# Last masks of an attention on another engine, and a reordered slot calculation

## The diff under test

The masks of group 31 are made by VectorE behind its threshold and signalled on a semaphore of their own; GpSimd skips them. `route_slots` computes the part that needs only the expert number before it waits for the places, and the steps that only the gather addresses (`back_idx`) need stand in `route_back`, behind the chunk's stores. A chunk's calculation has nine steps with a semaphore increment of `slot_step` in place of eight.

```diff
@@ -145,7 +145,7 @@
         logits = sb("logits", [P, TILES, EXPERTS])
         rt = sb("rt", [P, 4, TILES, EXPERTS])
         mask_b = sb("mask_b", [P, TILES, EXPERTS], BF16)
-        rs = sb("rs", [P, 9, TILES])
+        rs = sb("rs", [P, 10, TILES])
         slot_idx = sb("slot_idx", [P, TILES], U32)
         back_idx = sb("back_idx", [P, TILES], U32)
         xg = sb("xg", [CAPH, 2, XB * 2, DM])
@@ -180,7 +180,7 @@
         last_step = [sem(f"last_step{j}") for j in range(JH)]
         third_read, last_done = sem("third_read"), sem("last_done")
         thr_step, thr_done = sem("thr_step"), sem("thr_done")
-        masked = sem("masked")
+        masked, masked_last = sem("masked"), sem("masked_last")
         max_done = sem("max_done")
         pk_step, pk_done, peaks_T, pkT_saved = pair("pk_step"), pair("pk_done"), pair("peaks_T"), pair("pkT_saved")
         st_done = pair("st_done")
@@ -275,7 +275,7 @@
         PARTS1_AT = {(c - 1) * ITERS // CHUNKS + 2 + n: (2 * c + n // PARTS, n % PARTS) for c in range(1, CHUNKS) for n in range(2 * PARTS)}
         BIAS_AT = {8: 0, 16: 1, 24: 2, 25: 3}
         SETUP = 10
-        ROUTE, SLOT = 8, 8
+        ROUTE, SLOT = 8, 9
         LOADS = [(0, 1), (1, 1)] + [(it, 2) for it in range(2, ITERS, 2)]
         LOAD_DMAS = 4
         LOAD_OF = {it: n for n, (it, size) in enumerate(LOADS)}
@@ -502,22 +502,31 @@
             def route_slots(c):
 
                 cs = slice(c * CH, (c + 1) * CH)
-                who, place, keep, slot, tmp = (rs[:, i, cs] for i in (1, 4, 5, 6, 7))
+                who, place, keep, slot, tmp, base = (rs[:, i, cs] for i in (1, 4, 5, 6, 7, 9))
+                pool.wait_ge(rstep, ROUTE * c + 5)
+                nc.gpsimd.tensor_scalar(slot, who, -float(CAP), float(EXPERTS * CAP - 1), ALU.mult, ALU.add).then_inc(slot_step, 1)
+                pool.wait_ge(slot_step, SLOT * c + 1)
+                nc.gpsimd.tensor_tensor(base, slot, spill[:, cs], ALU.subtract).then_inc(slot_step, 1)
                 pool.wait_ge(rstep, ROUTE * (c + 1))
                 nc.gpsimd.tensor_scalar(keep, place, float(CAP), None, ALU.is_le).then_inc(slot_step, 1)
-                nc.gpsimd.tensor_scalar(tmp, who, -float(CAP), float(EXPERTS * CAP - 1), ALU.mult, ALU.add).then_inc(slot_step, 1)
                 pool.wait_ge(slot_step, SLOT * c + 2)
-                nc.gpsimd.tensor_tensor(slot, tmp, place, ALU.add).then_inc(slot_step, 1)
-                pool.wait_ge(slot_step, SLOT * c + 3)
-                nc.gpsimd.tensor_tensor(tmp, slot, spill[:, cs], ALU.subtract).then_inc(slot_step, 1)
+                nc.gpsimd.tensor_tensor(tmp, base, place, ALU.add).then_inc(slot_step, 1)
                 pool.wait_ge(slot_step, SLOT * c + 4)
                 nc.gpsimd.tensor_tensor(tmp, tmp, keep, ALU.mult).then_inc(slot_step, 1)
+                pool.wait_ge(slot_step, SLOT * c + 5)
+                nc.gpsimd.tensor_tensor(tmp, tmp, spill[:, cs], ALU.add).then_inc(slot_step, 1)
+                pool.wait_ge(slot_step, SLOT * c + 6)
+                nc.gpsimd.tensor_copy(slot_idx[:, cs], tmp).then_inc(slots_ready, 1)
+
+            def route_back(c):
+
+                cs = slice(c * CH, (c + 1) * CH)
+                place, keep, slot = (rs[:, i, cs] for i in (4, 5, 6))
+                nc.gpsimd.tensor_tensor(slot, slot, place, ALU.add).then_inc(slot_step, 1)
+                pool.wait_ge(slot_step, SLOT * c + 7)
                 nc.gpsimd.tensor_tensor(slot, slot, keep, ALU.mult).then_inc(slot_step, 1)
-                pool.wait_ge(slot_step, SLOT * c + 6)
-                nc.gpsimd.tensor_tensor(tmp, tmp, spill[:, cs], ALU.add).then_inc(slot_step, 1)
+                pool.wait_ge(slot_step, SLOT * c + 8)
                 nc.gpsimd.tensor_copy(back_idx[:, cs], slot).then_inc(slot_step, 1)
-                pool.wait_ge(slot_step, SLOT * c + 7)
-                nc.gpsimd.tensor_copy(slot_idx[:, cs], tmp).then_inc(slots_ready, 1)
 
             def scatter(c):
 
@@ -534,7 +543,8 @@
                     s, k = back(h, p, 2), back(h, p, 1)
                     if live(s[0]):
                         for j in range(JH):
-                            masks(*s, j)
+                            if 2 * s[0] + s[1] < ITERS - 1:
+                                masks(*s, j)
                     if live(k[0]):
                         split_peaks(0, *k)
                     if live(s[0]):
@@ -547,6 +557,7 @@
                     if it - 6 in OUT_AT:
                         route_slots(OUT_AT[it - 6])
                         scatter(OUT_AT[it - 6])
+                        route_back(OUT_AT[it - 6])
                     if it < CHUNKS:
                         add_bias(0, it, bo_b[0])
                     if it in PARTS_AT and PARTS_AT[it][1] < PARTS - 1:
@@ -587,6 +598,7 @@
             rstd(1, CHUNKS - 1)
             route_slots(CHUNKS - 1)
             scatter(CHUNKS - 1)
+            route_back(CHUNKS - 1)
             for r in range(RING):
                 pool.wait_ge(ey_done, r + 1)
                 pool.dma_start(w1_ring[:, r], w1[RING + r]).then_inc(w_again[r], 16)
@@ -1038,7 +1050,10 @@
                     mm = nc.tensor.matmul(out[:, kt * SEQ:(kt + 1) * SEQ], k[:, kt * P:(kt + 1) * P], q,
                                           start=(L == 1), stop=(L == 1), skip_group_check=True)
                 if L == 0:
-                    pe.wait_ge(masked, n + 1)
+                    if 2 * h + p == ITERS - 1:
+                        pe.wait_ge(masked_last, j + 1)
+                    else:
+                        pe.wait_ge(masked, n + 1)
                     for kt in range(KT):
                         for qt in range(KT):
                             mm = nc.tensor.matmul(out[:, kt * SEQ + qt * P:kt * SEQ + (qt + 1) * P], drop[:, j, qt, kt * P:(kt + 1) * P], neg_b[:],
@@ -1438,10 +1453,21 @@
                     if count:
                         choose(*k)
 
+                def last_masks(h, p):
+                    dve.wait_ge(thr_done, ITERS)
+                    for j in range(JH):
+                        dve.wait_ge(st_done[0], JH * (ITERS - 2) + j + 1)
+                        for qt in range(KT):
+                            u = KT * j + qt
+                            ins = nc.vector.tensor_scalar(drop[:, j, qt, :], s_sb[:, p, u, :], thr[:, p, u:u + 1], None, ALU.is_lt)
+                        ins.then_inc(masked_last, 1)
+
                 def step(h, p):
                     it = 2 * h + p
                     for j in range(JH):
                         lists0(h, p, j)
+                        if j == 3 and it == ITERS:
+                            last_masks(*back(h, p, 1))
                         if j == 3 and it in OUT_AT:
                             add_attention(0, OUT_AT[it])
                         if j == 3 and it == OUT_LAG:
@@ -1578,7 +1604,7 @@
             dve.wait_ge(rstep, ROUTE * CHUNKS + 1)
             nc.vector.reciprocal(prob, esum).then_inc(rstep, 1)
             dve.wait_ge(rstep, ROUTE * CHUNKS + 2)
-            dve.wait_ge(slot_step, SLOT * (CHUNKS - 1) + 1)
+            dve.wait_ge(slot_step, SLOT * (CHUNKS - 1) + 3)
             nc.vector.tensor_tensor(weight, prob, keep, ALU.mult).then_inc(rstep, 1)
             dve.wait_ge(rstep, ROUTE * CHUNKS + 3)
 
```

## The computation

```python
# x: (8, 256, 128), 16 heads of 8
scores = einsum('bhqd,bhkd->bhqk', Q, K) / sqrt(D)
thresh = top_k(scores, 27)[0][..., -1:]
scores = where(scores < thresh, -inf, scores)
attn = softmax(scores)
...
expert_idx = argmax(softmax(tokens @ gate_w.T))
mask = one_hot(expert_idx, 16)
locations = cumsum(mask, axis=0) - 1
mask = mask * (locations < 160)
# tokens that fit go to row `location` of their expert
h = relu(dispatch @ w1)
ans = combine_weights @ (h @ w2)
```

## The kernel as it stood

| | |
|---|---|
| median of 3 executions | 918.23 us |
| profiled execution, its time | 920.91 us |
| its span | 919.1 us |
| mean granted TensorE clock | 0.909 |
| busy PE / DVE / ACT / POOL | 72% / 79% / 63% / 47% |
| chain that ended last, share of DVE / PE / ACT / POOL | 41% / 22% / 11% / 8% |
| `drop` masks on POOL (L467) | 256 instructions, 230.6 us, 920 ns each |

### Profiler output for the unedited kernel

The page is one execution under the profiler, slowest core; times in us unless marked ns, Lnnn a source line. Parts: engine busy times, 40 slices in busy tenths (PEclk is TensorE's granted clock), DMA queues, the critical chain, the costliest instruction groups (busy, mean ns, idle before and its releaser), DMA issues.

```text
span 919.1 us, 16528 instructions
## 1 busy us (share of the span) xinstructions
PE 660.5 (72%) x4761; PEld 390.3 (42%) x4808; DVE 726.9 (79%) x2431; ACT 583.0 (63%) x1693; POOL 431.8 (47%) x739
## 2 busy tenths in 40 slices
PE   6567777778687777777777877289174877778777
PEld 3233434344344344343434433189142444444445
DVE  6599999999999999999999994226376677777552
ACT  5577878888688787787877773022042677676521
POOL 3255647464474673645665457331657333332130
PEclk9799998999899998899998988589686899999989
DMA  2234010010010100100020011064112222221001
GB/s 80 74 105 120 25 37 21 16 42 15 18 40 14 44 26 26 32 14 27 15 59 24 24 47 52 17 168 120 45 29 70 81 87 85 79 85 53 2 12 34
DMA packets 44644, 45.11 MB, mean 49 GB/s; under 512 B 4580, under 2 KB 34276, under 8 KB 44556
## 3 DMA queue, kind: packets, MB, share of 16 engines
q1 hardware_dynamic: 42252, 37.77, 13.2%
q0 software_dynamic: 2304, 6.29, 2.4%
HBM read 33.04 MB, written 11.01 MB: 48 GB/s over the span
## 4 chain that ended last, share of the span: by engine, by line
DVE 41%; PE 22%; issue 11%; ACT 11%; POOL 8%; DMA 6%; SPq 1%; DVEq 0%; ACTq 0%; POOLq 0%
DVE rest L1315 8%; DVE top L1310 7%; DVE top L1296 6%; DVE top L1303 6%; ACT sign L701 6%; DVE top L1321 5%; PE ps L1072 3%; DMA ring<-parts_d 2%; PE ps L1194 2%; PE ps L1038 2%; PE ps L1203 2%; DMA parts_d<-hT 2%; PE ps L999 2%; PE ps L947 2%; POOL xn_all L601 2%
## 5 line engine op out<-in xcount | busy, mean ns | idle before, releaser
L467 POOL TENSOR_SCALAR drop<-s_sb,thr 128x256 bf16<-128x256 f32 x256 | 230.6, 920 | 164.7 <-DVE thr L1370 164.6
L701 ACT ACTIVATE sign<-s_sb,top 128x256 bf16<-128x256 f32 x512 | 253.2, 496 | 43.2 <-DVE top L1296 41.2
L999 PE MATMUL ps<-sign,far_b 128*128 128x512 bf16 x209 | 86.0, 412 | 87.4 <-DVE top L1321 68.5
L1000 PE MATMUL ps<-ones_b,low_b 128*128 128x512 bf16 x256 | 103.1, 403 | 17.2 <-ACT sign L701 15.1
L1296 DVE MAX8 top<-s_sb 128x8 f32<-128x256 f32 x256 | 95.0, 412 | 16.8 <-ACT s_sb L711 16.5
L1315 DVE MATCH_REPLACE8 rest<-top,ps 128x256 f32<-128x256 f32 x256 | 104.4, 413 | 0.0
L1004 PE MATMUL ps<-ring 128*128 128x256 bf16 x512 | 102.8, 284 | 0.0
L1038 PE MATMUL ps<-ring 128*128 128x256 bf16 x512 | 97.0, 287 | 6.0 <-ACT e_sb L679 3.5
L1321 DVE MAX8 top<-rest 128x8 f32<-128x256 f32 x256 | 98.0, 414 | 0.0
L1310 DVE MAX8 top<-ps 128x8 f32<-128x256 f32 x256 | 96.0, 416 | 2.2 <-PE ps L1004 2.2
L1303 DVE MAX8 top<-ps 128x8 f32<-128x256 f32 x256 | 94.9, 412 | 2.1 <-PE ps L1004 2.1
(11 more groups left out here) (163 smaller groups left out, 1254.3 us busy)
## 6 DMA issues: line engine op xcount, KB each, us to landing
parts_d<-hT SPq DMA_DIRECT2D x96, 64.0 KB, 2.6
ring<-parts_d SPq DMA_DIRECT2D x102, 48.0 KB
ring<-parts_d SPq DMA_DIRECT2D x34, 144.0 KB
ring<-parts_d SPq DMA_DIRECT2D x45, 96.0 KB
ring<-parts_d SPq DMA_DIRECT2D x15, 288.0 KB
ring<-in_w SPq DMA_DIRECT2D x16, 256.0 KB, 2.9
ring<-in_w POOLq DMA_DIRECT2D x16, 256.0 KB, 3.8
dispatched<-zero_rows SPq DMA_DIRECT2D x1, 1280.0 KB, 7.3
```

The source lines that it names most:

```text
L467: ins = nc.gpsimd.tensor_scalar(drop[:, j, qt, :], s_sb[:, p, u, :], thr[:, p, u:u + 1], None, ALU.is_lt)
L701: ins = nc.scalar.activation(sign[:, r, j % 2, qt, :], s_sb[:, p, u, :], ACT.Sign, scale=-1.0, bias=top[:, p, u, 8 * r + 7:8 * r + 8], acc ...
L999: nc.tensor.matmul(out, far_b[:], sign[:, r, j % 2].rearrange("p q n -> p (q n)"), start=True, stop=False, skip_group_check=True)
L1000: nc.tensor.matmul(out.rearrange("p (a n) -> p a n", n=P), low_b[:], ones_b[:].unsqueeze(1).to_broadcast([P, JH, P]), start=False, stop=Fa ...
```

## A guess before measuring

The prediction took a chain from the last group's threshold through the experts to bound the kernel where the change acts. Earlier product 1.9 us plus slots 0.8 us make 2.7 us, from 918.23 to 915.5 us, range 912.5 to 918.3 us.

## Measured

Faster: a run takes 0.56% less time than it did.

| | before | changed |
|---|---|---|
| median, 14 executions each | 919.96 us | 914.96 us |
| lowest to highest | 916.08 to 925.75 | 911.89 to 919.56 |
| ratio | | 0.9944 (95%: 0.9925 to 0.9962) |
| profiled execution | 920.91 us | 917.39 us |

A forecast was written before the change was run, and what follows sets the result against it.

The forecast's parts named there:

- The earlier product: TensorE's mask product for unit 1, behind the last threshold: to start near 562.6 us in place of 564.48 us, 1.9 us earlier.
- The step between masks: On VectorE, last group: 0.40 to 0.45 us between full-width masks, estimated from a 383 ns operation at half the width.
- TensorE's own time between the two units: Behind the last threshold: TensorE needs about 0.7 us between units 0 and 1, so unit 1's product starts near 562.6 us.
- Units 2 and 3 are not binding: Last group: these units come after unit 1's value sums and had their masks by 568.0 us, so they don't bind.
- nearly whole: From the last group's threshold through the experts: a chain with little beside it, so time lost there reaches the end nearly whole.
- The slots, forecast at 0.8 us: Last chunk on GpSimd: nine small steps before the first store, 2.33 us, become five, about 1.5 us; 0.8 us saved.
- The forecast danger: Experts or second attention: TensorE is granted less clock after the shifted tail and loses 5 us, giving about 920.5 us.

The follow-up runs named there:

- the slots alone: The change without its masks, which stay on GpSimd, against the kernel before: 920.16 us against 918.44 us, ratio 1.0014.
- the slots lengthened: The kernel before with 18 further dependent additions of zero on GpSimd ahead of the last chunk's slot numbers: 924.10 us against 918.94 us, ratio 1.0064.

## Review

### Why the prediction was right, and where it was off

The prediction was that the masks on VectorE bring TensorE's mask product for unit 1, the second pair of query tiles, 1.9 us forward, that the shorter slots bring 0.8 us, and that both reach the end: 2.7 us, from 918.23 to 915.5 us. The changed kernel took 914.96 us.

**That the time came out so near is in part luck.** The kernel before took 919.96 us in that comparison, and not 918.23 us, and the gain was 5.0 us (ratio 0.9944, 0.9925 to 0.9962). A second comparison of the same two kernels gave 1.4 us by the medians and 2.0 us by the ratio (0.9978, 0.9956 to 1.0001). The mean of the two ratios is 0.9961, 3.6 us. The forecast of 2.7 us is a ratio of 0.9971, just outside the first interval and inside the second. The links that the traces show sum to 2.4 us.

**The main cause** is that the last group's masks, on which all later work hangs, are ready earlier. On GpSimd eight masks took 7.20 us behind the last threshold; on VectorE they took 2.19 us. With this part of the change alone the kernel was faster by ratios of 0.9971 (0.9949 to 0.9994) and 0.9964 (0.9941 to 0.9987) in two comparisons. With six idle masks put ahead of the real ones on VectorE, so that the product began 3.54 us behind the threshold where it had begun 3.76 us behind it, the gain was gone (1.0006, 0.9985 to 1.0028). With GpSimd's masks for the first two units made twice in the kernel before, which put the product 3.6 us later, the kernel took 923.84 us in place of 918.44 us.

**The earlier product, forecast at 1.9 us: right, by two errors that cancel.** It started 1.82 us behind the threshold, not 3.76 us: 1.94 us earlier. The step between masks was put at 0.40 to 0.45 us; it was 0.26 us. That forecast came from the recorded 383 ns of an operation of half the width, and a recorded duration is not the distance to the next one: each mask lasted 0.35 us by the record. So unit 1's masks were ready 1.2 us behind the threshold, and TensorE didn't wait for them. What set the pace was TensorE's own time between the two units, put at 0.7 us: it was 1.11 us here, at half clock, and 0.73 us in one of the other traces. The masks were also quicker than VectorE's MAX8 over the same 256 values, which stood 0.33 us apart. The Trainium skill, "VectorE: DVE Perf Modes", section "The perf-mode tier table", gives an fp32 `tensor_scalar` out of SBUF twice the plain rate; the trace agrees in the direction, 0.26 against 0.33 us, and doesn't show the mode itself.

**"Units 2 and 3 are not binding": it held, but not with room to spare, and it left out the copy behind them.** TensorE didn't wait for these masks in either trace of the kernel before. In the second of them, at a higher clock, the last unit's product started 0.25 us behind GpSimd's last mask. And behind those masks GpSimd copies the last group's values. With VectorE's masks early and GpSimd busy with eight idle ones as before, TensorE waited 2.27 us for that copy, the last value sums began 0.65 us later than with GpSimd free, though TensorE ran at full clock up to there, and the ratio was 0.9985 (0.9970 to 1.0001). The change moves all eight masks, so this second link never held it back.

**That what is gained there reaches the end "nearly whole": not quite, for the clock took a part back.** Two groups of four traces tell: the whole change twice and its masks alone twice, against the kernel before twice, the slots alone and the slots lengthened. On average the product came 2.08 us earlier with the masks on VectorE, the last value sums 2.28 us earlier (7.15 us behind the threshold in place of 9.43 us), and the last chunk's residual add only 1.53 us earlier (13.09 in place of 14.62 us). The 0.75 us between the last two went to TensorE's clock: the projection took 1.16 us in each of the four with masks on GpSimd, and 1.51 to 2.08 us in the four with masks on VectorE. There the granted clock had fallen to 0.50 at 1.0 to 1.4 us behind the threshold, came back to 1.00 at 4.4 to 4.8 us, and was down at 0.50 again at 11.2 to 11.6 us, while the projection, begun at about 11 us, ran. With the masks on GpSimd it came back at 5.4 to 9.8 us and fell again only at 15.8 to 18.2 us, when the projection was over. So with the earlier product the next fall of the clock came earlier too, onto the projection; with the idle masks ahead of it on VectorE, and the product late again, the projection took 1.16 us. In the first trace of the change TensorE had been busy for all of 3.00 us before the clock came back, and for 4.13 of 6.60 us before it fell. The Trainium skill, "TensorE: Matmul & The Clock Gate", section "Part 1: The HAM clock gate", says that activity releases the throttle; the trace agrees with this for the return, after those 3.00 us. What sets the moment of the fall the traces don't settle.

**The slots, forecast at 0.8 us: the link was right, 0.84 us; its effect on the time isn't shown directly.** From the last place step to the first store the link took 1.58 us in place of 2.42 us. With this part alone the time didn't fall (1.0014, 0.9992 to 1.0036), and the whole change was no faster than its masks alone. But with the same link lengthened by 4.98 us the kernel took 924.10 us in place of 918.94 us, 3.1 to 8.5 us more by the interval, in which one for one lies.

**The sum.** The links shown are 1.53 and 0.84 us, 2.4 us, and the forecast was 2.7 us. What the first comparison had above it isn't explained by any link. The first two traces differ by 2.1 us ahead of the last threshold, to the changed kernel's disadvantage, and by 2.9 us in the MLP, to its advantage. Both differences come up between two traces of one kernel: unchanged, its last threshold ended at 560.72 and 564.25 us; changed, its last stretch took 49.73 and 52.84 us, with a granted clock of 0.93 and 0.72 in the same 18 us of it. The forecast danger, a lower clock in the experts or the second attention, did not show in the time; a lower clock came in the projection, at 0.75 us.

Open remains whether the true gain is nearer 2.4 us or 4 us.

### What to carry to other kernels

Where a series of small steps on one engine opens a tail, look at all that stands behind it on that engine, also what seems to have time to spare: here a copy of 0.25 us behind GpSimd's masks would have been the next limit and kept 0.65 us of the gain. To learn whether a link of a microsecond reaches the end, lengthen it by five; its own gain drowns in the spread of this kernel, 914 to 925 us for one program. A recorded duration is not the pace of a series: time the series, here 2.19 us for eight masks of 0.35 us. And before a difference between two traces is explained, trace one of the kernels again: stretches that the change doesn't touch moved by 3 us. Look at the granted clock behind the place that a change shortens, too: here it took 0.75 us of the gain back.

### What the runs showed of the hardware

Masks on VectorE got slower beside masks on GpSimd. Eight masks on VectorE took 2.19 us alone, 0.26 us apart and 0.35 us for one; with masks of the same kind on GpSimd beside them they took 3.62 us, 0.54 us for one (median), while one of GpSimd's took 0.93 us (median), against a mean of 0.92 us in the kernel before. The Trainium skill, "SBUF — State Buffer", section "SBUF: two separate sides", says that a two-port operation of VectorE and GpSimd take one pair of ports in turn, each for a whole instruction. The trace agrees in the direction only: within those 3.62 us GpSimd made nearly four masks of its own in 0.9 us each, which leaves no room for VectorE's if either had the ports to itself for the whole recorded time.

Small steps on GpSimd, 128 rows of 4 values, stood 0.26 to 0.30 us apart where one needed the one just before it. Where not, they stood 0.14 to 0.16 us apart, but 0.21 to 0.31 us behind the first step after a long wait. So the number of dependent steps, more than the number of steps, was the price of the slots: from the first of the last chunk's steps behind the places to its first store went 1.49 us with five steps, and 2.33 us with nine.
